# Clearing a PSUM bank with a ScalarE copy in place of a TensorE product with zeros

## The diff under test

TensorE's product of zeros that wrote bank 6 is gone. ScalarE writes zeros into bank 6 with a copy from the constant tile of zeros, once ahead of the loop and then directly behind each carry copy, for which it waits until that copy is complete. TensorE waits for the clear where it waited for the carry copy.

```diff
@@ names of the semaphores
-        "gap diag spread_gap decay rescaled " + \
+        "gap diag spread_gap decay rescaled emptied " + \
@@ block.scalar
+            def empty():
+                act.copy(k.psum[:, B_BANK, 0:RW], k.zeros[:, :]).then_inc(s["emptied"], 1)
+
             def carry(p, block):
                 act.wait_ge(s["summed"], p + 1)
                 act.copy(k.sums[:, 1:, :][:, ds(block, 1), :].rearrange("p a n -> p (a n)"),
                          k.psum[:, B_BANK, 0:RW]).then_inc(s["carried"], 1)
+                act.wait_ge(s["carried"], p + 1)
+                empty()
 
@@
+            empty()
             for n in range(-2, NQ + LAG):
@@ block.tensor, gather_up
                 pe.matmul(k.psum[:, A_BANK + pair, 0:RW], pick[n % 2][:, 2 * pair, :], rows[:, 0], start=True, stop=True)
-                if p:
-                    pe.wait_ge(s["carried"], p)
-                pe.matmul(k.psum[:, B_BANK, 0:RW], k.zeros[0:1, 0:P], k.zeros[0:1, :], start=True, stop=True)
+                pe.wait_ge(s["emptied"], p + 1)
                 pe.matmul(k.psum[:, ds(bank, 1), 0:RW].rearrange("p a n -> p (a n)"), pick[n % 2][:, 2 * pair + 1, :],
                           rows[:, 1], start=False, stop=True, skip_group_check=True).then_inc(s["summed"], 1)
```

## What the kernel has to compute

```python
N, E = 6250, 100000            # nodes, edges
L, H, HD, D = (3, 8, 32, 256)  # layers, heads, head width, width
for l in range(L):
    ...
    scores = jnp.sum(q_dst * kt, axis=-1) / scale
    scores = scores * mu[l].T[edge_type]
    m = jax.ops.segment_max(scores, dst, num_segments=N)
    e = jnp.exp(scores - m[dst])
    s = jax.ops.segment_sum(e, dst, num_segments=N)
    w = e / (s[dst] + 1e-10)
    agg = jax.ops.segment_sum(V[src] * w[..., None], dst, num_segments=N)
    ...
```

## Baseline

| | |
|---|---|
| median of 3 runs | 6773.18 us (6771.54 to 6774.21) |
| the profiled execution: its time, its span | 6781.22 us, 6779.6 us |
| TensorE matmul busy, of the span | 6110.9 us (90%) |
| VectorE busy | 4593.5 us (68%) |
| ScalarE busy | 3511.4 us (52%) |
| GpSimd busy | 2692.2 us (40%) |
| mean granted TensorE clock | 0.967 |
| carry copies (pairs) in the three layers | 1248, 371 ns each |

### Its profile

How to read it: one execution, slowest core, us unless ns; L and a number is a source line. 1 busy time by engine, 2 the same in 40 slices (tenths; PEclk the granted TensorE clock), 3 DMA queues, 4 the chain that set the end, 5 groups by cost and what they waited for, 6 DMA issues and landing times. The chain is left out here.

```text
span 6779.6 us, 96638 instructions
## 1 busy us (share of the span) xinstructions
PE 6110.9 (90%) x25596; PEld 4168.6 (61%) x25596; DVE 4593.5 (68%) x8670; ACT 3511.4 (52%) x8139; POOL 2692.2 (40%) x3024
## 2 busy tenths in 40 slices
PE   2798999998998799999899889999998978999999
PEld 1595666665668566666566676666665655666666
DVE  3558999995555699999745559999994542332323
ACT  0266777774224577777522357777772222222223
POOL 2417777771001577777400137777760000000000
PEclk9899999998999899999899989999998998999999
DMA  4288878773006887777510388878771011000000
GB/s 102 86 282 253 235 235 234 237 236 106 31 31 210 259 235 234 235 236 235 172 36 31 115 285 235 236 235 235 235 215 59 31 31 32 25 12 25 25 25 19
DMA packets 609757, 1020.91 MB, mean 151 GB/s; under 512 B 113447, under 2 KB 442499, under 8 KB 609379
## 3 DMA queue, kind: packets, MB, share of 16 engines
q0 software_dynamic: 207120, 674.60, 33.2%
q1 hardware_dynamic: 396115, 341.29, 16.8%
q10 hardware_dynamic: 6144, 0.73, 0.1%
HBM read 855.76 MB, written 160.59 MB: 150 GB/s over the span
## 5 line engine op out<-in xcount | busy, mean ns | idle before, releaser
L977 POOL DMA_INDIRECT arena<-scratch_rows,idx_key x2496 | 2359.8, 945 | 912.8 <-issue 666.2
L1064 PE MATMUL psum<-table,arena 128*128 x4992 | 1317.2, 388 | 85.8 <-ACT arena L994 68.1
L1064 PEld LDWEIGHTS psum<-table,arena 128*128 128x128 f32 x4992 | 948.4, 193 | 239.4 <-issue 92.5
L1080 PE MATMUL psum<-arena 128*128 128x264 f32 x2496 | 820.3, 411 | 185.6 <-issue 151.2
L388 POOL TENSOR_TENSOR arena<-arena 128x4 f32<-128x4 f32 x117 | 23.3, 199 | 2333.7 <-DVE arena L360 2333.7
L1084 PE MATMUL psum<-arena 128*128 128x264 f32 x2496 | 903.9, 445 | 0.0
L1014 ACT COPY table<-psum 128x264 f32 x1248 | 463.2, 371 | 716.3 <-PE psum L1084 714.4
L1151 DVE TENSOR_TENSOR arena<-psum,arena 128x1024 f32<-128x1024 f32 x624 | 751.6, 1205 | 80.2 <-DMA arena<-scratch_rows,idx_key 54.4
L1001 ACT ACTIVATE arena<-iota_row,keycol 128x128 bf16<-128x128 f32 x2496 | 796.7, 393 | 0.0
L1166 DVE TENSOR_TENSOR arena<-psum,arena 128x1024 f32<-128x1024 f32 x624 | 754.7, 1210 | 2.8 <-ACT psum L1019 2.8
L1157 DVE TENSOR_REDUCE arena<-arena 128x32 f32<-128x1024 f32 x624 | 751.6, 1204 | 0.4
(11 more groups left out here) (221 smaller groups left out, 8135.0 us busy)
## 6 DMA issues: line engine op xcount, KB each, us to landing
scratch_rows<-arena SPq DMA_DIRECT2D x294, 384.0 KB, 3.0
arena<-scratch_keyrow SPq DMA_DIRECT2D x624, 128.0 KB, 4.5
arena<-scratch_rows,idx_key POOLq DMA_INDIRECT x2496, 4.3
scratch_state<-arena SPq DMA_DIRECT2D x52, 512.0 KB, 4.1
arena<-scratch_state SPq DMA_DIRECT2D x52, 512.0 KB, 3.8
arena<-scratch_state POOLq DMA_DIRECT2D x147, 128.0 KB, 3.3
arena<-scratch_masks SPq DMA_DIRECT2D x156, 96.0 KB
arena<-in_L_ffn_W SPq DMA_DIRECT2D x6, 2048.0 KB, 12.9
```

The source lines that it names most:

```text
L977: pool.indirect_dma_start(out=slots(n)[:, q, 0:KV], out_offset=None, in_=dram.rows, in_offset=bass.IndirectOffsetOnAxis(ap=k.idx_key[:, m: ...
L1064: t = pe.matmul(k.psum[:, 2 * (n % 2) + q // 2, (q % 2) * D:(q % 2 + 1) * D], pick_t[n % 2][:, q, :], k.queries[:, ds(blocks[q], 1), :].re ...
L1080: pe.matmul(k.psum[:, A_BANK + pair, 0:RW], pick[n % 2][:, 2 * pair, :], rows[:, 0], start=True, stop=True)
```

## Measured

About level: a run takes 0.17% less time than it did.

The changed kernel takes 6761.26 us (median of 17 runs, 6753.41 to 6766.73) against 6773.18 us before (17 runs, 6764.85 to 6781.1). The ratio is 0.9983, with a 95% interval from 0.9976 to 0.999: about 12 us faster, under a quarter of what was forecast.

What follows compares the result with a forecast made beforehand. The prediction took VectorE as the nearly full engine bounding the gain at 112 us, expected 53 us from TensorE's relief and nothing lost at ScalarE: 6773 - 53 = 6720 us, range 6665 to 6785 us.

Steps and rivals of the forecast that it cites:

- TensorE's relief: Edge stage: 0.28 us of matmul time a pair leaves TensorE; up to 72 us gain, some 53 us expected.
- So ScalarE costs little: Edge stage: ScalarE's added clear and wait fit its idle time, about 97% full, so nothing is added to the time.
- the clear's 0.47 us a pair: ScalarE, each pair: new copy about 0.37 us plus some 0.1 us of lost overlap, against 0.54 us idle.
- VectorE is the engine that is left full: Edge stage: VectorE's work is unchanged; its idle share, 31 of 880 us, bounds the gain at 112 us.
- The clear's duration: ScalarE's new copy of zeros: about as long as the carry copy, 0.37 us, estimated from two copies.
- the bank's longer turn: Carry then clear: about 0.4 us longer, hidden by TensorE behind the next pair's expansion and first product.
- The way to a slower kernel: Edge stage: clear and ordering cost ScalarE 0.60 us a pair, over its 0.54 us idle; 75 us more, 6848 us.

## Looking back

### Why the prediction was wrong

The change takes a zero product off TensorE, and puts a clearing copy behind each of ScalarE's carry copies. The forecast was 6720 us, 53 us faster; it became 12 us faster (6761.26 us).

**The main cause.** ScalarE's clears gave back nearly all that TensorE's relief had won. With the clears left out (and with them a part of the computation), and TensorE relieved as in the change, the kernel took 6653.5 us, 121 us less than before and 108 us less than the change. With the clears and TensorE's product both in, it took 6910.8 us, 137 us more than before. Most of the 108 us goes through a single instruction. Once a chunk VectorE needs a small exponential, the fade, from ScalarE, which stands in ScalarE's order behind a carry copy, now its clear, and two activations. It came in time before (no wait in the trace), and VectorE waited for it 150 times after (56.0 us). Putting the fade ahead of the last of these activations, with all of ScalarE's work as in the change, gave 6696.2 us, 65 us less than the change. A second place is that of the exponents, which VectorE needs for its weighing, also once a chunk: from the start of the reduction ahead of it to the start of the weighing it was 1.13 us before and 1.37 us with the change.

**The step that failed: "So ScalarE costs little".** The prediction set the clear's 0.47 us a pair against ScalarE's 0.54 us of idle time a pair, saw that it fits, and put the cost in time at nothing. It did fit: ScalarE was busy for 821 of 880 us, 93% (about 97% had been forecast). Yet the clears cost 108 us of the time: ScalarE's idle time lay ahead of the carry copies, and it was what brought ScalarE to the fade in time. Filling it made the results that VectorE waits for late, even though ScalarE was never the fullest engine. A mean of idle time did not show this; the distance between each result of ScalarE and VectorE's use of it does (before, the fade ended at 1141.34 us, the rescaling started at 1141.61).

**The relief's size was too small.** The forecast put what TensorE's relief can bring at 72 us, the idle time of VectorE's waits named for TensorE, expected three quarters of it, 53 us, and took 112 us, all of VectorE's idle time, as the bound. Alone it brought 121 us. The idle time itself was read rightly: some 0.50 us a chunk went away, 78 us over 156 chunks. But the three places of a chunk where VectorE had waited became 0.73 us shorter, 114 us in all, since a wait also ends the overlap of two VectorE instructions. Besides, the steps behind each stage's last chunk head became shorter by 21 us in all (91.6 to 70.6 us), outside the stretch from which the forecast was scaled; some 20 us were lost again ahead of VectorE's multiplications, most of it in waits for gathered rows.

**Luck in the number.** The direction was right, and 6761 us lies inside the stated range, but only as the difference of two terms that were both too small: 121 us in place of 53 for the relief, and 108 us in place of nothing for ScalarE. With ScalarE's cost at nothing the time would have been some 6654 us, below the range.

**What held.** VectorE is the engine that is left full: 847 of 880 us after the change, and 859 with the clears left out. The clear's duration, estimated at 0.37 us, was 383 ns. TensorE hides the bank's longer turn (carry copy, then clear): its second product waited for the clear for 7.8 us in the whole program of the change.

**The way to a slower kernel** (ScalarE sets the pace if a clear costs more than its idle time, 6848 us) had the right engine and the wrong mechanism: ScalarE kept idle time, and cost by lateness.

**What stays open.** Some 42 us of the clears' cost remain when the fade is moved. The traces place them at the exponents (0.24 us a chunk, some 37 us) and in the steps behind each stage's last chunk head (88.3 us in all against 70.6 without the clears), less some 20 us that the kernel without the clears loses, mostly in waits for gathered rows. What lengthens those last steps was not separated: TensorE's granted clock differed there too (in the first stage, from the last multiplication to the last addition, its mean was 0.86 with the fade moved and 0.95 without the clears). Moving the exponents as well, on another chip, took the wait for them away (29.4 to 0.7 us), but 0.16 of the 0.24 us a chunk came back at the fade, and the kernel took 6744.5 us, since the granted clock of TensorE fell in 33 places where it had fallen in 4. So no run shows what moving the exponents is worth by itself.

### What to carry to other kernels

Before moving work to an engine with room, list what the fullest engine takes from that engine, and read how long before its use each of these results is ready; look at the smallest of these distances, and not at the mean idle time alone. Here the 0.27 us of distance at the fade decided, and the 0.54 us of idle time a pair did not help. When work is moved all the same, look first for a short instruction that others wait for behind long ones that nobody waits for yet: putting it 0.72 us earlier was worth 65 us, five times the change itself.

### What the runs showed of the hardware

A wait on VectorE cost its idle time and some 0.08 us of lost overlap besides: at the fade 0.35 us of idle time and 0.44 us from start to start, at one of TensorE's sums 0.26 and 0.34. So the idle times summed from a trace understated here what the removal of the waits brought: 0.50 us of idle time a chunk, 0.73 us of the chunk's time at the same places.

A ScalarE copy of 128x264 zeros from SBUF into PSUM took 383 ns, and the copy of as much from PSUM 370 ns; TensorE's product of zeros that wrote the same bank took 282 ns.

TensorE's granted clock was 1.00 between 680 and 1560 us of the kernel before, with TensorE busy for 831 of the 880 us. In the kernel with the fade and the exponents moved TensorE was busy for 751 us of the same stretch, and the clock was 0.98: in the three stages it fell 33 times to the lower level, 1.2 GHz, at 1.6 us a time; at the fall that was followed up, TensorE had just waited twice for ScalarE (0.40 and 0.70 us). An engine relieved of work became slower in places, and a reordering that removed a wait lost more by it than it gained.
